# The first seven units of an attention kernel in a written-out order, and the squares of the output weights on ScalarE

**Trace summary.** The page is one execution under the profiler, slowest core; times in us unless marked ns, Lnnn a source line. Parts: engine busy times, 40 slices in busy tenths (PEclk is TensorE's granted clock), DMA queues, the critical chain, the costliest instruction groups (busy, mean ns, idle before and its releaser), DMA issues.

```text
span 626.3 us, 18078 instructions
## 1 busy us (share of the span) xinstructions
PE 595.2 (95%) x7572; PEld 525.3 (84%) x7572; DVE 537.1 (86%) x1072; ACT 393.8 (63%) x617; POOL 336.4 (54%) x324
## 2 busy tenths in 40 slices
PE   7787879999999999999999999999999999999994
PEld 6566768889898888989898888989888898988883
DVE  6978569989888998979898998989899898889886
ACT  6766546566666666667666656766665667665670
POOL 2853565464555646456554745556464645546463
PEclk9998989999999999999999999999999999999998
DMA  8656104124060603416060421606041240505001
GB/s 295 192 121 147 40 18 98 40 78 95 35 137 19 147 7 87 85 36 135 19 149 22 96 59 51 121 18 153 19 108 30 69 85 24 131 19 129 8 12 41
DMA packets 36272, 49.69 MB, mean 79 GB/s; under 512 B 2784, under 2 KB 22240, under 8 KB 36192
## 3 DMA queue, kind: packets, MB, share of 16 engines
q1 hardware_dynamic: 36048, 48.41, 31.4%
q10 hardware_dynamic: 144, 0.13, 0.1%
HBM read 35.42 MB, written 12.58 MB: 77 GB/s over the span
## 4 chain that ended last, share of the span: by engine, by line
PE 79%; DVE 7%; POOL 6%; ACT 4%; issue 2%; DMA 1%; SPq 0%; POOLq 0%; DVEq 0%; ACTq 0%
PE ps L565 23%; PE ps L430 23%; PE ps L460 7%; PE ps L398 5%; PE ps L409 5%; PE ps L518 4%; PE ps L547 4%; PE ps L548 4%; DMA small<-in_L_attn_wv 1%; POOL Sm L1318 1%; DVE Qs L957 1%; PE ps L611 1%; PE ps L386 1%; POOL PP L1335 1%; DVE WqT L1090 1%
## 5 line engine op out<-in xcount | busy, mean ns | idle before, releaser
L430 PE MATMUL ps<-xT,WqT 128*128 128x256 f16 x1536 | 179.9, 274 | 3.0 <-DVE WqT L1090 3.0
L565 PE MATMUL ps<-WoT,pool 128*128 128x256 f16 x1440 | 170.1, 275 | 5.3 <-DVE pool L984 5.3
L430 PEld LDWEIGHTS ps<-xT,WqT 128*128 128x128 f16 x1536 | 147.7, 98 | 20.4 <-issue 2.6
L565 PEld LDWEIGHTS ps<-WoT,pool 128*128 128x128 f16 x1440 | 139.5, 99 | 22.1 <-DVE pool L984 5.8
L1329 POOL TENSOR_TENSOR small<-E,rr 128x576 f32<-128x576 f32 x64 | 73.8, 1153 | 96.2 <-DVE rr L979 96.2
L826 ACT ACTIVATE pool<-ps 128x512 f16<-128x512 f32 x128 | 69.5, 594 | 82.4 <-PE ps L548 81.5
L1335 POOL TENSOR_TENSOR PP<-small,PP 128x576 f16<-128x576 f32 x64 | 83.0, 1296 | 54.3 <-ACT PP L816 54.3
L780 ACT ACTIVATE Qs<-ps 128x576 f16<-128x576 f32 x128 | 82.5, 645 | 40.8 <-PE ps L430 40.7
L957 DVE TENSOR_TENSOR Qs<-ps,Qs 128x576 f16<-128x576 f32 x128 | 92.7, 725 | 6.1 <-ACT Qs L780 6.1
L1318 POOL TENSOR_TENSOR Sm<-Sm,mx 128x576 f32<-128x576 f32 x64 | 74.8, 1169 | 37.7 <-DVE mx L970 36.4
L984 DVE SCALAR_TENSOR_TENSOR pool<-ps,pool 128x512 f16<-128x512 f32 x128 | 81.8, 679 | 5.5 <-ACT pool L826 5.5
(11 more groups left out here) (129 smaller groups left out, 903.6 us busy)
## 6 DMA issues: line engine op xcount, KB each, us to landing
values<-Vn SPq DMA_DIRECT2D x32, 256.0 KB, 2.0
VW<-values SPq DMA_DIRECT2D x16, 480.0 KB
big<-values SPq DMA_DIRECT2D x16, 480.0 KB
X<-in_L_attn_x SPq DMA_DIRECT2D x16, 256.0 KB, 8.4
VW<-values SPq DMA_DIRECT2D x16, 240.0 KB
big<-values SPq DMA_DIRECT2D x16, 240.0 KB
out<-pool SPq DMA_DIRECT2D x15, 256.0 KB, 5.9
big<-in_L_attn_wq SPq DMA_DIRECT2D x4, 512.0 KB, 9.2
```

Of the source, the lines that this page charges most:

```text
L430: a = pe.matmul(banks[BANK_Q[f]][:, j * 256:j * 256 + 256], WqT[:, k, wl, h * 128:h * 128 + 128], xT[:, b % 2, k, xl, :], start=(n == 1), ...
L565: a = pe.matmul(out_view(b, t), OT[:, p, ol, h, t * 128:t * 128 + 128], WoT[:, 4 * g + h, wl, :], start=first, stop=(end and g == KV - 1), ...
```

**Timings so far.**

| | us |
|---|---|
| median of 3 runs (lowest, highest) | 629.27 (627.3, 630.91) |
| the profiled execution | 628.1 |
| its span | 626.3 |
| TensorE (PE) busy | 595.2 |
| VectorE (DVE) busy | 537.1 |
| ScalarE (ACT) busy | 393.8 |
| GpSimd (POOL) busy | 336.4 |
| mean granted clock of TensorE | 0.987 |

**Task.**

```python
def _L0_attn_ref(x, wq, wk, wv, wo):          # 16 heads, 4 key/value heads, head_dim 128
    b, t, _ = x.shape                         # 16, 256, 256
    q = (x @ wq.T).reshape(b, t, 16, 128).transpose(0, 2, 1, 3)
    k = (x @ wk.T).reshape(b, t, 4, 128).transpose(0, 2, 1, 3)
    v = (x @ wv.T).reshape(b, t, 4, 128).transpose(0, 2, 1, 3)
    k_full, v_full = jnp.repeat(k, 4, axis=1), jnp.repeat(v, 4, axis=1)
    scores = jnp.einsum('bhtd,bhsd->bhts', q, k_full) / np.sqrt(128)
    mask = (k <= q) & ((k < 4) | (k >= q - 31))   # positions: sink of 4, window of 32
    attn = _masked_softmax(scores, mask)
    out = jnp.einsum('bhts,bhsd->bhtd', attn, v_full)
    return out.transpose(0, 2, 1, 3).reshape(b, t, 2048) @ wo.T

x = L0_attn_x
x = x + _L0_attn_ref(_layernorm(x), wq, wk, wv, wo)
x = x + _L0_ffn_ref(_layernorm(x), weight, bias)   # int8 rounding of both operands, 256 x 256 product, scales, bias
return x
```

**Change tried.** The first seven units (t below FIRST = 7) are taken out of the loop on every engine and written out as a list of calls; the loop runs from 7 on and has no conditions for the start any more. The sum of squares of the output weights is made by ScalarE, in four operations with an accumulated sum, each into a column of its own, and TensorE adds the four columns in scale_sums. VectorE makes the low halves of all output weights. GpSimd keeps only the low half of v. The warm-up has 13 products and not 16, three loads are issued ahead of the first v_windows, and each engine's list interleaves the units in another order than the loop did. The new lists of TensorE and GpSimd are given whole, that of VectorE in its middle part and that of ScalarE to the first high half of an output weight; the rest is interleaved likewise. ScalarE's square of o0 stands after v_high(0, 0), where sequence 0 is still being started, and those of o1, o2 and o3 around k_high(1, 0), pt_evac(0) and exps(1).

```diff
             load_x(2)
-            v_windows(0)
+            load_x(3)
             sp.dma_start(idb[:, :], idb_d).then_inc(ld_idb, 16)
             sp.dma_start(wf[:, :, :], wf_d.rearrange("(t p) d -> p t d", p=128)).then_inc(ld_wf, 16)
             sp.dma_start(brow[:, :], b_v).then_inc(ld_b, 16)
             sp.dma_start(idf[:, :], idf_d).then_inc(ld_idf, 16)
-            load_x(3)
+            v_windows(0)
             load_x(4)
             v_windows(1)
...
-                elif name != "o":
+                else:
                     pe.wait_ge(w_s[SUMS_ORDER[SUMS_ORDER.index(name) - 1]], 1)
-                pe.wait_ge(w_am[name], 1)
-                c = SCALES[name]
-                pe.matmul(all_sums(name), small_ones[:, :], am[:, c:c + 1], start=True, stop=True).then_inc(w_all[name], 1)
-            def column_sums(names):
-                if names[0] == "o0":
+                if name == "o":
                     pe.wait_ge(v_l, 2)
-                    pe.wait_ge(cst_ok, 5)
-                for n in names:
-                    pe.wait_ge(w_sq[n], 1)
-                    sq = w_squares(n)
-                    for h in range(4):
-                        for k in range(2):
-                            a = pe.matmul(banks[BANK_OUT][:, 0:1], sq[:, h, 128 * k:128 * k + 128], one[:, 0:1],
-                                          start=(n == "o0" and h == k == 0), stop=(n == "o3" and h == 3 and k == 1))
-                a.then_inc(w_col, 1)
+                n = KV if name == "o" else 1
+                pe.wait_ge(w_am[name], n)
+                for c in range(SCALES[name], SCALES[name] + n):
+                    a = pe.matmul(all_sums(name), small_ones[:, :], am[:, c:c + 1], start=(c == SCALES[name]), stop=(c == SCALES[name] + n - 1))
+                a.then_inc(w_all[name], 1)
...
             scale_sums("v")
             q_fill(0, 0)
             q_fill(0, 1)
+            scale_sums("q1")
             scores(0)
-            scale_sums("q1")
             v_fill(0, 0)
             scale_sums("q2")
+            q_fill(1, 0)
+            scale_sums("q3")
+            q_fill(1, 1)
+            pe.wait_ge(v_l, 1)
+            k_fill(0, 1)
             v_fill(0, 1)
-            q_fill(1, 0)
-            q_fill(1, 1)
-            kv_fill(0)
-            column_sums(("o0", "o1", "o2"))
-            for t in range(1, NU - 3):
+            scores(1)
+            q_fill(2, 0)
+            x_transpose(1)
+            q_fill(2, 1)
+            pe.wait_ge(xt_ok, 2)
+            pe.wait_ge(k_l, 2)
+            k_fill(1, 0)
+            p_transpose(0)
+            q_fill(3, 0)
+            q_fill(3, 1)
+            scores(2)
+            pe.wait_ge(k_l, 3)
+            v_fill(1, 0)
+            pe.wait_ge(s_m, 3)
+            v_fill(1, 1)
+            pv(0, 0)
+            pv(0, 1)
+            scale_sums("o")
+            q_fill(4, 0)
+            q_fill(4, 1)
+            p_transpose(1)
+            pe.wait_ge(v_l, 3)
+            k_fill(1, 1)
+            scores(3)
+            q_fill(5, 0)
+            q_fill(5, 1)
+            p_transpose(2)
+            x_transpose(2)
+            pv(1, 0)
+            pv(1, 1)
+            out_proj(0)
+            scores(4)
+            pe.wait_ge(xt_ok, 3)
+            pe.wait_ge(k_l, 4)
+            k_fill(2, 0)
+            q_fill(6, 0)
+            p_transpose(3)
+            pv(2, 0)
+            pv(2, 1)
+            q_fill(6, 1)
+            scores(5)
+            out_proj(1)
+            pv(3, 0)
+            pv(3, 1)
+            pe.wait_ge(k_l, 5)
+            v_fill(2, 0)
+            p_transpose(4)
+            out_proj(2)
+            scores(6)
+            pv(4, 0)
+            pv(4, 1)
+            out_proj(3)
+            q_fill(7, 0)
+            q_fill(7, 1)
+            p_transpose(5)
+            pe.wait_ge(v_l, 5)
+            v_fill(2, 1)
+            out_proj(4)
+            for t in range(FIRST, NU - 3):
...
                 act.wait_ge(w_loaded(name), 16)
                 src, hi, _, _ = w_views(name, None)
-                act.activation(hi, src, ACT.Square, accum_out=am[:, SCALES[name]:SCALES[name] + 1]).then_inc(w_am[name], 1)
+
+                n, c = ("o", SCALES["o"] + int(name[1])) if name[0] == "o" else (name, SCALES[name])
+                act.activation(hi, src, ACT.Square, accum_out=am[:, c:c + 1]).then_inc(w_am[n], 1)
...
+            weight_low("q3")
+            q_low(2, 0)
+            s_peak(1)
+            q_low(2, 1)
+            ln_stats(2)
+            k_low(1, 0)
+            ln_norm(2)
+            s_mask(2)
+            probs(1)
+            s_peak(2)
+            q_low(3, 0)
+            q_low(3, 1)
+            scale("o")
+            v_low(1, 0)
+            v_low(1, 1)
+            probs(2)
+            weight_low("o0")
+            q_low(4, 0)
+            q_low(4, 1)
+            s_mask(3)
+            o_low(0, 0)
+            s_peak(3)
+            o_low(0, 1)
+            weight_low("o1")
+            ln_stats(3)
+            probs(3)
+            k_low(1, 1)
+            q_low(5, 0)
+            s_mask(4)
+            o_low(1, 0)
+            o_low(1, 1)
+            q_low(5, 1)
+            s_peak(4)
+            k_low(2, 0)
+            o_low(2, 0)
+            o_low(2, 1)
+            probs(4)
+            q_low(6, 0)
+            weight_low("o2")
+            s_mask(5)
+            ln_norm(3)
+            s_peak(5)
+            o_low(3, 0)
+            q_low(6, 1)
+            o_low(3, 1)
+            weight_low("o3")
+            probs(5)
+            s_mask(6)
+            v_low(2, 0)
+            s_peak(6)
+            o_low(4, 0)
+            o_low(4, 1)
+            out_scale()
...
             weight_squares("k")
             ln_split(0)
             weight_high("k", (0,))
+            weight_high("k", (1,))
             weight_squares("q0")
             weight_squares("v")
             weight_high("q0", (0,))
             weight_high("q0", (1,))
             k_high(0, 0)
+            weight_squares("q1")
             weight_high("v")
             q_high(0, 0)
-            weight_high("k", (1,))
             q_high(0, 1)
-            weight_squares("q1")
+            weight_high("q1")
             weight_squares("q2")
-            weight_high("q1")
+            weight_squares("q3")
             v_high(0, 0)
+            weight_squares("o0")
+            q_high(1, 0)
+            weight_high("q2")
+            q_high(1, 1)
+            exps(0)
+            ln_split(1)
+            k_high(0, 1)
             v_high(0, 1)
-            exps(0)
-            weight_high("q2")
-            q_high(1, 0)
-            q_high(1, 1)
-            weight_squares("q3")
-            for t in range(1, NU - 3):
+            weight_high("q3")
+            p_high(0)
+            x_evac(1)
+            q_high(2, 0)
+            q_high(2, 1)
+            weight_squares("o1")
+            k_high(1, 0)
+            pt_evac(0)
+            q_high(3, 0)
+            exps(1)
+            weight_squares("o2")
+            weight_squares("o3")
+            ln_split(2)
+            q_high(3, 1)
+            v_high(1, 0)
+            p_high(1)
+            v_high(1, 1)
+            exps(2)
+            weight_high("o0")
...
-            def squares(name):
-                pool.wait_ge(w_loaded(name), 16)
-                pool.tensor_tensor(w_squares(name), w_tile(name), w_tile(name), ALU.mult).then_inc(w_sq[name], 1)
-            def weight_low(name, js=(0, 1)):
-                src, hi, lo, c = w_views(name, None if len(js) == 2 else js[0])
-                if name == "v":
-                    to = E[:, :, :, :].rearrange("p u s k -> p (u s k)")[:, 0:1024].rearrange("p (k r) -> p k r", k=2)
-                    pool.wait_ge(w_s[name], SCALE_OPS)
-                else:
-                    to = src
-                    pool.wait_ge(w_h[name], js[-1] + 1)
-                pool.tensor_tensor(to, src, up[:, c:c + 1].unsqueeze(2).to_broadcast(list(src.shape)), ALU.mult).then_inc(w_c[name], len(js))
-                pool.wait_ge(w_h[name], js[-1] + 1)
-                pool.wait_ge(w_c[name], js[-1] + 1)
-                pool.tensor_tensor(lo, to, hi, ALU.subtract).then_inc(w_l[name], len(js))
+            def weight_scaled(name):
+                src, _, _, c = w_views(name, None)
+                pool.wait_ge(w_s[name], SCALE_OPS)
+                pool.tensor_tensor(w_scaled(name), src, up[:, c:c + 1].unsqueeze(2).to_broadcast(list(src.shape)), ALU.mult).then_inc(w_c[name], 2)
+            def weight_low(name):
+                _, hi, lo, _ = w_views(name, None)
+                pool.wait_ge(w_h[name], 2)
+                pool.wait_ge(w_c[name], 2)
+                pool.tensor_tensor(lo, w_scaled(name), hi, ALU.subtract).then_inc(w_l[name], 2)
...
             ln_low(0)
+            ln_rstd(1)
+            weight_scaled("v")
             weight_low("v")
-            ln_rstd(1)
-            squares("o0")
             s_shift(0)
-            squares("o1")
```

(199 more changed lines are left out.)

1 line of the change is left out of this document (removed).

**Effect.** Run time went down by 1.6%.

The changed kernel takes 618.71 us (median of 4 runs, 617.67 to 619.67), the kernel before 628.3 us beside it. The ratio is 0.9841, with a 95% interval of 0.9802 to 0.9879: about 9.6 us faster.

The account below looks back on a forecast made before the run. The prediction took TensorE to bound the kernel, with 16.4 us idle in waits before 90 us; gains of 4, 2.5, 0.5 and about 1 us, less about 1 us, gave 7 us less: 622 us, 8 times in 10 between 614 and 630.

Parts of the forecast that it names:

- Only the first 90 us can change: Whole kernel: TensorE is busy for all of the 180 us after 120 us, so the change can only win in the first 90 us.
- GpSimd's 8.8 us leave the chain between 64 and 90 us: Between 64 and 90 us: low halves of two output-weight tiles move to VectorE, 4 of 6.2 us idle come back.
- 2.5 of the 4.9 us between 40 and 64 us come back: Between 40 and 64 us: the first output projection comes after other work, so 2.5 us of TensorE's idle time return.
- 0.5 of the 5.3 us before 40 us: Between 16 and 40 us: only 0.5 us idle returns, as loads and scales bound it and ScalarE is fuller.
- About 1 us of clock comes back from a fuller TensorE: TensorE's granted clock: with TensorE fuller, about 1 us comes back.
- About 1 us lost where the written-out order meets the loop: Where the written-out order meets the loop: a loss of about 1 us, counted against the gains.
- The other side: Before 40 us: one late scale or square on fuller ScalarE holds all units; gaps grow to 20 us, 633 us; slower 0.13.
- The sum of 7 us: Whole kernel: gains of 4, 2.5, 0.5 and about 1 us, less about 1 us, make 7 us less: 622 us.

**Why the prediction was right, and where it was wrong.**

The main cause of the outcome: GpSimd no longer makes the low halves of two tiles of output weights between the softmax steps of two units, 8.8 us of its time, and TensorE's idle time between 64 and 90 us fell from 6.2 to 0.05 us. With that alone changed, in the loop order of before, that idle time was 0.27 us and the kernel took 620.09 us beside 627.8 (ratio 0.9881, 0.9851 to 0.9911): 7.7 us, where the whole change brought 9.6 us in one set of runs (618.71 us, ratio 0.9841) and 12.9 us in another (615.87 us, ratio 0.9793). With the halves put back on GpSimd in the changed kernel, 3.5 us of idle time stood there again.

That part is not the only one with such an effect. The written-out order with the squares on ScalarE, and the halves left on GpSimd, took 620.29 us (ratio 0.9887, 0.985 to 0.9923), 7.5 us faster than before: TensorE's idle time fell by 4.1 us between 16 and 64 us and by 2.7 us between 64 and 90 us. The two overlap, so the order adds 2.5 to 5.5 us by the ratios to what the halves bring (in the first set the intervals overlap, so the size is uncertain). No run separates the order from the squares, the shorter warm-up and the order of the loads that came with it. The order also held a fault that cost 3.7 to 6.7 us: the second half of v of the first sequence was made too late.

- *Only the first 90 us can change.* Right. From 120 to 300 us TensorE is busy for all 180 us in both, and its idle time between 90 and 120 us is 0.6 and 0.7 us.
- *GpSimd's 8.8 us leave the chain between 64 and 90 us, worth 4 of the 6.2 us of TensorE's idle time.* The mechanism was right and the term too small: 0.05 us of idle time remain, so 6.15 us came back. In the trace of before the normalization and the low half of the probabilities of two units each stood behind one of those pairs, and with the pairs moved to VectorE and nothing else changed 5.9 us of the gap closed.
- *2.5 of the 4.9 us between 40 and 64 us come back, as the first output projection comes after other work.* This step failed. The wait of 4.9 us for that projection's operand did go, but 4.4 us of idle time stand in its place, since the written-out order put the second half of v of the first sequence behind both q fills of unit 1 and a k fill: its low half ended at 31.6 us and not 24.4, and TensorE waited 4.4 us (2.4 in another execution) for the windows of v from DRAM. With that fill and its high and low half moved forward on their three engines the kernel took 610.98 us, and the idle time of the stretch was 0.05 us. The route through DRAM is a store, then eight loads issued one after the other. The prediction has no term for it; the trace gives its length as 15.2 us, from the end of the last low half to the landing of the last load.
- *0.5 of the 5.3 us before 40 us.* The idle time fell by 1.5 us, three times the term, and what remains is mostly one wait of 3.6 us, of the first scores for the low half of q (the longest such wait before was 2.0 us). No run isolates the gain; the move of the squares to ScalarE at other places in the loop order brought nothing (621.2 us beside 620.09 without it), as TensorE then waited 3.9 us for a square.
- *About 1 us of clock comes back from a fuller TensorE.* Wrong for the change as a whole: busy time went from 595.2 to 595.8 us with fewer products. Between 64 and 90 us the granted clock rose from 0.93 to 1.00, but in the 24 us ahead it fell from 0.93 to 0.86 behind the new wait, and between 8 and 16 us from 1.00 to 0.79, where 12 products of a k fill took 2.72 us and not 1.48. The cause of this early drop stays open; it is in every kernel with the written-out order. With the halves moved alone the clock gave 2.1 us back (593.1 us of busy time with the same products), and in the written-out order with v moved forward TensorE was busy for 591.3 us. The term is right as a mechanism; the slow products behind the wait for the windows and those near the start stand against it.
- *About 1 us lost where the written-out order meets the loop.* Not seen: no further idle time in 90 to 120 us.
- *The other side, a fuller ScalarE that holds all units behind one late square.* It did not happen in the changed kernel. It did in part where the squares stood in the loop order, with a wait of 3.9 us.

The sum of 7 us stands beside 9.6 and 12.9 us in the two sets of runs. That it came out near is in part luck. Between the two profiled executions, 8.4 us apart, the middle stretch gave 2 us less than its term and the clock 1.6 us less, while the stretch after 64 us gave 2.15 us more, the one before 40 us 1 us more, the first 16 us 0.6 us that the sum had no term for, and the loss at the loop did not come.

**What to carry to other kernels.**

Ask of each helper engine what stands between two steps of its chain: 8.8 us of work that was cheap by its share (GpSimd was busy for 54% of the span) set 7.7 us of the time, and moving it took a few edited lines. When an order is written out anew, add up the longest route through memory first, here low half, store, and loads back from DRAM, and place its first step by that length; late it cost 3.7 to 6.7 us here, early it cost nothing that the runs show. A removed wait shows only as far as the next one, so look at what TensorE waits for afterwards, stage by stage, even when the total pleases.

**What the runs showed of the hardware.**

VectorE and GpSimd stretched each other's operations. In the kernel before, the low half of an output weight took 1.28 us on VectorE with GpSimd idle. These rows of the changed kernel's timeline, VectorE's and then GpSimd's, show two pairs that overlap: at 51.6 us VectorE began first and kept 1.24 us, and GpSimd's product took 2.08 us where it otherwise took 1.15; at 59.1 us GpSimd began first and kept 1.15 us, and VectorE took 1.80 us:

```profile
51.59 1.24 DVE L1165 SCALAR_TENSOR_TENSOR WoT<-pool,up,WoT 128x1024 f16<-128x1024 f32 x1
...
59.51 1.80 DVE L1165 SCALAR_TENSOR_TENSOR WoT<-pool,up,WoT 128x1024 f16<-128x1024 f32 x1
```

```profile
51.76 2.08 POOL L1421 TENSOR_TENSOR small<-E,rr 128x576 f32<-128x576 f32 x1 [6.82 <-DVE rr L1049]
...
59.07 1.15 POOL L1410 TENSOR_TENSOR Sm<-Sm,mx 128x576 f32<-128x576 f32 x1 [0.37 <-DVE mx L1040]
```

The Trainium skill ("GPSIMD Engine Reference", Key points) says that GpSimd shares its SBUF interfaces with VectorE and contends with VectorE instructions that have two SBUF inputs; these have two, and the rows agree. The Trainium skill ("GPSIMD Engine Reference", Engine selection) puts a two-input elementwise operation on GpSimd at about twice VectorE's time. Here a whole tile cost GpSimd four operations of 1.05 to 1.15 us, 4.4 us in all, and VectorE one of 1.24 to 1.80 us; two and a half to three and a half times. GpSimd went over the tile twice, once to scale and once to subtract, and VectorE did both in one operation; for one pass of GpSimd, about 2.2 us, against VectorE's 1.28 us undisturbed the factor is 1.7.
